# Turning all eight banks of a layer boundary on VectorE and moving them by DMA

**Profiler page.** How to read it: one execution, slowest core, us unless ns; L and a number is a source line. 1 busy time by engine, 2 the same in 40 slices (tenths; PEclk the granted TensorE clock), 3 DMA queues, 4 the chain that set the end, 5 groups by cost and what they waited for, 6 DMA issues and landing times.

```text
span 549.1 us, 6705 instructions
## 1 busy us (share of the span) xinstructions
PE 538.2 (98%) x2420; PEld 445.1 (81%) x2420; DVE 505.6 (92%) x544; ACT 442.2 (81%) x542; POOL 50.7 (9%) x26
## 2 busy tenths in 40 slices
PE   6999999999999999999999999999999999999995
PEld 4788888888888887888888888888888888888885
DVE  5999989899898987999998998898999999999997
ACT  6999988878876846787777787779889889889675
POOL 0000000000000000320000000220220220220453
PEclk9999999999999999999999999999999999999998
DMA  8999999999999999999999999978999999999222
GB/s 337 417 420 420 418 420 419 419 418 421 420 420 421 393 273 421 420 421 423 422 419 421 421 423 421 412 290 335 356 408 409 412 417 410 400 379 378 121 77 77
DMA packets 32193, 207.68 MB, mean 378 GB/s; under 512 B 3744, under 2 KB 4640, under 8 KB 7968
## 3 DMA queue, kind: packets, MB, share of 16 engines
q1 hardware_dynamic: 31440, 206.01, 92.9%
q10 hardware_dynamic: 720, 1.25, 0.6%
HBM read 203.57 MB, written 2.10 MB: 375 GB/s over the span
## 4 chain that ended last, share of the span: by engine, by line
PE 92%; DVE 3%; DMA 2%; issue 1%; ACT 1%; POOLq 0%; POOL 0%; DVEq 0%
PE bank L472 19%; PE bank L463 19%; PE bank L466 19%; PE bank L421 10%; PE bank L430 10%; PE bank L426 10%; DVE low L591 2%; DMA raw<-in_adj_t_dram 2%; PE bank L522 1%; PE bank L514 1%; DMA nodes<-in_x_dram 1%; DVE blocks L614 1%; ACT high L279 0%; DVE stat_low L598 0%; PE bank L486 0%
## 5 line engine op out<-in xcount | busy, mean ns | idle before, releaser
L591 DVE TENSOR_TENSOR low<-raw,high 128x2048 fp32r<-128x2048 f32 (+1 forms) x264 | 440.8, 1708 | 32.5 <-ACT high L279 15.6
L279 ACT ACTIVATE high<-raw 128x2048 fp32r<-128x2048 f32 x128 | 241.5, 1912 | 43.3 <-DMA raw<-in_adj_t_dram 30.8
L275 ACT ACTIVATE high<-raw 128x512 fp32r<-128x512 f32 (+1 forms) x136 | 136.2, 1003 | 23.6 <-DMA raw<-in_adj_dram 23.4
L472 PE MATMUL bank<-low,stat_high 128*128 128x512 f32 x508 | 137.5, 392 | 0.1
L463 PE MATMUL bank<-high,stat_low 128*128 128x512 f32 x508 | 135.9, 389 | 0.0
L466 PE MATMUL bank<-high,stat_high 128*128 128x512 f32 x508 | 135.9, 389 | 0.0
L463 PEld LDWEIGHTS bank<-high,stat_low 128*128 128x128 f32 x508 | 95.4, 188 | 20.0
L466 PEld LDWEIGHTS bank<-high,stat_high 128*128 128x128 f32 x508 | 95.4, 188 | 20.0
L472 PEld LDWEIGHTS bank<-low,stat_high 128*128 128x128 f32 x508 | 94.2, 188 | 19.2 <-DVE low L591 0.5
L421 PE MATMUL bank<-high,stat_high 128*128 128x512 f32 x248 | 79.1, 393 | 5.1 <-ACT high L275 5.1
L430 PE MATMUL bank<-low,stat_high 128*128 128x512 f32 x248 | 78.9, 393 | 0.0
(11 more groups left out here) (67 smaller groups left out, 138.4 us busy)
## 6 DMA issues: line engine op xcount, KB each, us to landing
raw<-in_adj_t_dram SPq DMA_DIRECT2D x128, 1024.0 KB, 11.8
raw<-in_adj_dram SPq DMA_DIRECT2D x61, 1024.0 KB, 14.1
nodes<-in_x_dram SPq DMA_DIRECT2D x7, 256.0 KB, 14.3
out_dram<-nodes SPq DMA_DIRECT2D x7, 256.0 KB, 2.0
raw<-in_adj_dram SPq DMA_DIRECT2D x3, 512.0 KB, 8.3
moved<-blocks SPq DMA_DIRECT2D x16, 96.0 KB, 6.4
raw<-in_adj_dram SPq DMA_DIRECT2D x2, 256.0 KB, 3.8
raw<-in_adj_dram ACTq DMA_DIRECT2D x2, 256.0 KB, 5.7
```

The lines of the kernel that those rows point to most:

```text
L275: act.activation(high[u % HIGHS][:, cols], raw[u % RAWS][:, cols], ACT.Copy, accum_out=row_parts[:, tile:tile + 1, h * HALF_BANKS + p])\
L279: act.activation(high[u % HIGHS][:, cols], raw[u % RAWS][:, cols], ACT.Copy)\
L472: mm = pe.matmul(psum[k][:, :], s_high[:, m, :], a_low[:, cols], start=False, stop=(g == GROUPS - 1 and m == GROUP - 1))
L591: dve.tensor_tensor(low[u % LOWS][:, cols], raw[u % RAWS][:, cols], high[u % HIGHS][:, cols].bitcast(fp32), ALU.subtract).then_inc(low_rea ...
```

**Timings so far.**

| What | Value |
|---|---|
| time, median of 3 runs (lowest to highest) | 550.79 us (550.51 to 550.97) |
| profiled execution: time, span | 550.91 us, 549.1 us |
| TensorE busy | 538.2 us, 98% |
| VectorE busy | 505.6 us, 92% |
| ScalarE busy | 442.2 us, 81% |
| loads and other transfers on the kernel's DMA queue | 206.01 MB, 92.9% of 16 engines |
| chain that ended last | TensorE 92%, VectorE 3%, DMA 2% |
| VectorE busy, 225 to 330 us | 101.29 of 105 us |
| VectorE busy, 400 to 420 us | 19.93 of 20 us |
| TensorE's waits of over 0.1 us | 5.1 us for the first high part, 0.7 us for one bank near the end |

**Task.**

```
out0 = evecs @ (exp(-evals * t)[:, None] * (evecs.T @ x))     # evecs = adj, 4096 x 4096; x is 4096 x 128
x    = layernorm(x + out0)
d    = rowsum(adj) ** -0.5
out1 = ((d[:, None] * adj * d[None, :]) @ x) @ W.T + b        # W is 128 x 128
out  = layernorm(x + out1)
```

**Change tried.** The second boundary no longer uses TensorE or ScalarE. VectorE turns all eight banks in 32 x 32 blocks, two first (into the freed `evac` buffers) and six later (into `blocks`), and 16 DMAs for each of the two batches carry the blocks to their partitions. The last two groups of the second product run banks 0 and 1 for both groups first, so that these two are complete twelve units before the pass ends. The residual is added from `moved` in SBUF; for banks 2 to 7 this now takes place in the third pass, one per group of eight units.

```diff
--- before.py
+++ after.py
@@ -71,6 +74,10 @@
     MOVES = QUADS * QUADS
     LAST_BANKS = [0, 4, 2, 3]
 
+    order_1 = [(g, k) for g in range(GROUPS - 2) for k in range(BANKS)]
+    order_1 += [(g, k) for g in (GROUPS - 2, GROUPS - 1) for k in range(TURNED)]
+    order_1 += [(g, k) for g in (GROUPS - 2, GROUPS - 1) for k in range(TURNED, BANKS)]
+    ends_1 = [PASS + order_1.index((GROUPS - 1, k)) for k in range(BANKS)]
     order = [(g, k) for g in range(GROUPS - 2) for k in range(BANKS)]
     order += [(g, k) for g in (GROUPS - 2, GROUPS - 1) for k in range(BANKS - PAIRED)]
     order += [(g, k) for k in range(BANKS - PAIRED, BANKS) for g in (GROUPS - 2, GROUPS - 1)]
@@ -90,6 +97,11 @@
     def loaded_count(u, p):
 
         return 16 * sum(loads(v) > p for v in range(u % RAWS, u + 1, RAWS))
+
+    def products_with(G):
+
+        pas, g = divmod(G, GROUPS)
+        return PASS + 1 + max(order_1.index((g, k)) for k in range(BANKS)) if pas == 1 else (G + 1) * BANKS
 
     def through(u, p=None):
 
@@ -110,9 +122,9 @@
         stat_low = [sb(f"stat_low{s}", [P, GROUP, C], fp32r) for s in range(STATS)]
         nodes = sb("nodes", [P, TILES, C])
         scaled = sb("scaled", [P, GROUP, C])
-        evac = [sb(f"evac{s}", [P, BANK]) for s in range(EVACS)]
+        evac = sb("evac", [P, EVACS, BANK])
         blocks = sb("blocks", [P, QUADS, MOVED, GROUP, BLOCK])
-        moved = sb("moved", [P, QUADS, MOVED, GROUP, BLOCK])
+        moved = sb("moved", [P, MOVED * BANK])
         identity = sb("identity", [P, P])
         small_sb = sb("small_sb", [P, TILES + 1 + 2 * C])
         t_eff = sb("t_eff", [P, 1])
@@ -188,15 +200,23 @@
 
         def turn_number(c):
 
-            return c if c < TURNED else c - BANKS + TURNED
+            return c if c < TURNED else c - 2 * BANKS + TURNED
 
         def evac_of(c):
-            return evac[turn_number(c) % EVACS]
+            return evac[:, turn_number(c) % EVACS, :]
+
+        def by_quads(ap, banks):
+            return ap.rearrange("p (q z m r) -> p q z m r", q=QUADS, z=banks, m=GROUP)
+
+        def block_batch(banks):
+
+            source = blocks if banks == MOVED else by_quads(evac[:, 0:banks, :].rearrange("p z n -> p (z n)"), banks)
+            return source, by_quads(moved[:, 0:banks * BANK], banks)
 
         def spectrum(g):
 
             if g == 1:
-                return evac[TURNED].rearrange("p (m c) -> p m c", m=GROUP)
+                return evac[:, TURNED, :].rearrange("p (m c) -> p m c", m=GROUP)
             return scaled[:, :, :]
 
         def tiles_of(g):
@@ -220,18 +240,19 @@
                 if pas == 0:
                     source = adj[s * P:(s + 1) * P, 0:UNIT]
                 else:
-                    row = s if pas == 1 else order[s][0] * BANKS + order[s][1]
+                    g, k = (order_1 if pas == 1 else order)[s]
+                    row = g * BANKS + k
                     source = adj_t[row * P:(row + 1) * P, :]
                 for p in range(0, loads(u), 2 if u < SHARED else 1):
                     cols = part(p, loads(u))
                     sp.dma_start(raw[u % RAWS][:, cols], source[:, cols]).then_inc(raw_loaded[u % RAWS][p], 16)
 
-            def move_blocks(quads):
-                sp.wait_ge(blocks_turned, MOVED)
+            def move_blocks(banks, quads):
+                source, target = block_batch(banks)
                 for q in quads:
                     for a in range(QUADS):
-                        sp.dma_start(moved[a * BLOCK:(a + 1) * BLOCK, q].rearrange("p z m r -> p (z m r)"),
-                                     blocks[q * BLOCK:(q + 1) * BLOCK, a].rearrange("p z m r -> p (z m r)"))\
+                        sp.dma_start(target[a * BLOCK:(a + 1) * BLOCK, q].rearrange("p z m r -> p (z m r)"),
+                                     source[q * BLOCK:(q + 1) * BLOCK, a].rearrange("p z m r -> p (z m r)"))\
                             .then_inc(blocks_moved, 16)
 
             for u in range(UNITS):
@@ -242,8 +263,23 @@
                     load_x(u // BANKS + 1)
                 if u == SMALL:
                     sp.dma_start(small_sb[:, :], small).then_inc(small_loaded, 16)
-                if u - PASS - RAWS in (2, 3):
-                    move_blocks(range(QUADS // 2) if u - PASS - RAWS == 2 else range(QUADS // 2, QUADS))
+                if u == PASS + RAWS + 2:
+                    sp.wait_ge(blocks_turned, MOVED)
+                    move_blocks(MOVED, range(0, HALF))
+                if u == PASS + RAWS + 3:
+                    move_blocks(MOVED, range(HALF, QUADS))
+                if u == 2 * PASS:
+                    sp.wait_ge(blocks_turned, MOVED + TURNED)
+                    sp.wait_ge(bank_read, BANKS)
+                    move_blocks(TURNED, range(0, HALF))
+                if u == 2 * PASS + 1:
+                    move_blocks(TURNED, range(HALF, QUADS))
+                if u == 2 * PASS + RAWS + 5:
+                    sp.wait_ge(blocks_turned, MOVED + BANKS)
+                    sp.wait_ge(bank_read, BANKS + TURNED)
+                    move_blocks(MOVED, range(0, HALF))
+                if u == 2 * PASS + RAWS + 6:
+                    move_blocks(MOVED, range(HALF, QUADS))
                 load(u)
             for k in range(BANKS - 1):
                 sp.wait_ge(result_ready, k + 1)
@@ -291,7 +327,7 @@
                 elif pas == 1:
                     act.wait_ge(bank_read, g + 1)
                 if G >= STATS:
-                    act.wait_ge(products_done, (G - STATS + 1) * BANKS)
+                    act.wait_ge(products_done, products_with(G - STATS))
                 source = scaled[:, :, :] if pas == 2 else spectrum(g) if pas == 1 else nodes[:, tiles_of(g), :]
                 act.activation(stat_high[G % STATS][:, :, :], source, ACT.Copy).then_inc(stat_high_ready, 1)
 
@@ -299,8 +335,6 @@
                 pas, k = divmod(c, BANKS)
                 if pas == 2:
                     act.wait_ge(products_done, ends[k] + 1)
-                elif pas == 1:
-                    act.wait_ge(products_done, PASS + LAST + k + 1)
                 else:
                     act.wait_ge(bank_done, k + 1)
                 if turn_number(c) >= EVACS:
@@ -356,24 +390,21 @@
             stat_high_part(GROUPS)
             split_high(PASS + 1)
             stat_high_part(GROUPS + 1)
-            for u in range(PASS + 2, PASS + LAST + HIGHS):
+            for u in range(PASS + 2, 2 * PASS + HIGHS):
                 split_high(u)
-                if u % BANKS == 5 and GROUPS + 1 < u // BANKS + 1 < 2 * GROUPS:
-                    stat_high_part(u // BANKS + 1)
-
-            for k in range(BANKS):
-                evacuate(BANKS + k)
-                if k == 3:
+                g = (u - PASS) // BANKS + 1
+                if u % BANKS == 5 and 1 < g < GROUPS - 1:
+                    stat_high_part(GROUPS + g)
+                if u == PASS + LAST - 4:
+                    stat_high_part(2 * GROUPS - 1)
+                if u == 2 * PASS + 1:
                     scale(0)
-                if k == 5:
+                if u == 2 * PASS + 3:
                     normalise(0).then_inc(normed, 1)
-                if k != 3:
-                    split_high(PASS + LAST + HIGHS + k - (k > 3))
-            split_high(2 * PASS + HIGHS - 1)
             for u in range(2 * PASS + HIGHS, ends[0] + HIGHS):
                 split_high(u)
                 g = (u - 2 * PASS) // BANKS + 1
-                if g < GROUPS - 1 and u % BANKS == 6:
+                if g < GROUPS - 1 and u % BANKS == (7 if g == 2 else 6):
                     scale(g)
                 if g < GROUPS - 1 and u % BANKS == 7:
                     normalise(g).then_inc(normed, 1)
@@ -447,14 +478,16 @@
 
             def bank_products(u, between=None):
                 pas, s = divmod(u, PASS)
-                g, k = order[s] if pas == 2 else divmod(s, BANKS)
+                g, k = order[s] if pas == 2 else order_1[s]
                 G = pas * GROUPS + g
                 if k == 0:
                     pe.wait_ge(stat_ready, G + 1)
-                if g == 0 and pas == 1 and k >= TURNED:
+                if g == 0 and pas == 2:
+                    pe.wait_ge(blocks_turned, MOVED + k + 1)
+                elif g == 0 and k >= TURNED:
                     pe.wait_ge(blocks_turned, k - TURNED + 1)
                 elif g == 0:
-                    pe.wait_ge(bank_read, (pas - 1) * BANKS + k + 1)
+                    pe.wait_ge(bank_read, k + 1)
                 s_high, s_low = stat_high[G % STATS], stat_low[G % STATS]
                 a_high, a_low = high[u % HIGHS], low[u % LOWS]
                 pe.wait_ge(high_ready, through(u))
@@ -529,14 +562,7 @@
                 last_row_bank(k)
                 if k in range(2, 2 + TURNED):
                     turn(k - 2)
-            for u in range(PASS, PASS + LAST):
-                bank_products(u)
-
-            bank_products(PASS + LAST)
-            for k in range(1, BANKS):
```

(104 more changed lines are left out.)

**Predicted.** The prediction took TensorE to bound the kernel around the second boundary: 550.8 us, less 4.2 us for the transposes, plus 2 us of TensorE waiting as VectorE's lead is used up, gives 548.6 us, range 546.2 to 553.0.

**Effect.** The edit cost 1.1% of the run time.

The changed kernel takes 556.79 us (median of 6 runs, 556.30 to 558.84) against 550.79 us: a ratio of 1.011, with a 95% interval of 1.0096 to 1.0125. It is 6.0 us slower. The profiled execution took 557.08 us with a span of 554.7 us, 5.6 us more than before.

The account below looks back on a forecast made before the run.

Parts of the forecast that it names:

- The saving: Second boundary: taking its 32 transposes off TensorE saves about 4.2 us of TensorE's time.
- some 6 us of lead left to VectorE after the boundary: After the second boundary VectorE keeps about 6 us of an estimated 10 us lead, having given up some 4 us.
- The stall per batch: Each batch of 16 transfers takes some 17 us against about 14 us for five units: up to 3 us stall.
- The step that failed: Third pass: 7 us of VectorE's lead used, up to 13 with both stalls, against 6 us; TensorE waits 2 us.
- The rival: Third pass: both stalls in full, VectorE sets the pass, TensorE waits about 7 us, 553.5 us; chance of slower 0.32.
- the 3 us of VectorE's waits on ScalarE: Second boundary: with ScalarE's eight copies gone, some 3 us of VectorE's waits on ScalarE go, against 5.6 us more work.

**Why the prediction was wrong.**

The prediction was 548.6 us, faster by 0.4%; the time is 556.8 us, slower by 1.1%, above the range of 546.2 to 553.0.

**The main cause.** The 32 DMA transfers that carry the turned blocks cost the whole loss of 6.0 us. The changed kernel without them took 550.8 us, as much as the kernel before; with them made but read by nobody it took 557.5 us (554.5 to 558.1). They share the queue and the DMA engines with the loads: each batch of 16 takes some 10.6 us or more to issue, and around the second batch, in the kernel in which nobody read them, the rate was 242 GB/s for 410 without them, with the DMA engines full, and ScalarE waited 8.2 us for raw units. In the changed kernel itself the first batch did the damage: its last transfer landed 18 us after the turn (327.9 to 346.1 us), VectorE stood 5.4 us, TensorE 7.2 us, and the restart, at a granted clock of 0.62 in the first 5 us, cost 2.1 us more.

**The saving was right.** The transposes were priced at 4.2 us; TensorE's units with them took 3.2 us for 2.72 without, eight times over, so 3.9 us. The estimate of some 6 us of lead left to VectorE after the boundary was fair as well: in the kernel before it was 3.7 us at unit 10 of the third pass and back at 9.9 us by unit 45.

**The stall per batch was mis-sized.** "Up to 3 us per batch" came from 17 us of issue and landing against five units of VectorE, some 14 us. The first wait was 5.4 us: issue and landing took 18.2 us (a landing 8 us and more, not the 6.4 us of the first boundary), and VectorE was through its five units in 12.9 us (327.9 to 340.8 us).

**The step that failed is where the stall was charged.** The prediction set the stalls against VectorE's lead in low parts (how long before TensorE needs a unit's low part it is ready), of which it left 6 us. They fell on another chain with less slack: residual add, statistics, scales, high part and low part of the first operand of the third pass. In the kernel before, the first add, the low part of the operand and the first product that needs it are

```profile
340.85 0.68 DVE L634 TENSOR_TENSOR nodes<-bank,nodes 128x512 f32<-128x512 f32 x1
...
356.58 0.68 DVE L598 TENSOR_TENSOR stat_low<-scaled,stat_high 128x512 fp32r<-128x512 f32 x1
```

```profile
360.75 1.08 PE L463 MATMUL bank<-high,stat_low 128*128 128x512 f32 x4
```

so the operand was ready at 357.3 us and TensorE asked for it at 360.75 us: 3.5 us of slack. The change draws on it three times: TensorE arrives 3.3 us earlier (at 357.4 us), thanks to the transposes it no longer makes; the first add comes 5.3 us later (at 346.17 us); and the chain from there is 2.0 us longer, with five low parts of units between its links where there were four. 3.3 + 5.3 + 2.0 - 3.5 = 7.1 us, and the trace shows 7.2, where the prediction had charged TensorE 2 us. The clock's 2.1 us were not in the sum at all: -3.9 + 7.2 + 2.1 = +5.4 us.

**The rival had the right sign and the wrong wait.** It said that the stalls come in full, VectorE sets the whole third pass, TensorE waits about 7 us, and the time is 553.5 us. That TensorE waited 7.2 us agrees by luck: in the changed kernel TensorE waited for no low part in the third pass, and with the transfers left out VectorE's work left a lead of 3.4 us or more. VectorE's 4.2 us of added work does not cost the time by itself. What the new order lacks is the slack in which the kernel before hides the transfers: that kernel, with the same 32 transfers added unread, took 551.1 us, no more than without. How far the added work and how far the order of the operands takes this slack was not told apart.

**Removing one wait does not remove the loss.** With the wait for the first batch taken away the kernel took 555.4 us, with the operand's chain shortened 558.6 us, with both 555.7 us. The loss moves from one batch to the other. In the changed kernel the second batch made VectorE wait only 0.9 us, with the shorter chain not at all, and in the two kernels that no longer waited for the first batch 5.6 and 3.9 us. VectorE came to that add 16.6 to 16.7 us after its last turn in each of the four kernels; the batch landed 17.5 and 15.6 us after it where VectorE had stood for the first batch, and 22.2 and 20.5 us after it where it had not. While VectorE stood, the loads, which wait for its low parts, stood too (8.5 and 9.7 us at the longest, for 3.9 and 4.7 us), and from 370 to 375 us the DMA share was 0.76 and 0.75, for 1.00 and 0.97. With both edits the lead went to 0.1 us, and TensorE waited in five places between 390 and 512 us. One more link with little slack is the low part of the operand of group 2, the third pass's third group of eight units: the change makes it behind the low part of the very unit that needs it first, and TensorE waited 1.65 to 1.8 us there in these three kernels and 2.9 us in the one with unread transfers; without the transfers the operand had 2.5 us to spare, in the kernel before 5.6 us.

**Where the 3.9 us went without the transfers.** That kernel only equals the one before: TensorE still waited 1.8 us for the first operand, its restart and two small waits near the end took about 1.3 us, and its profile is 0.8 us shorter (548.3 against 549.1 us), which the medians don't show. The wait of 1.8 us is there because the operand's chain loses its 3.5 us of slack even without the transfers: TensorE asks 3.2 us sooner, at 357.55 us, and the chain, which begins at 340.83 us as before, ends 2.0 us later, at 359.3 us. Of the 3 us of VectorE's waits on ScalarE that the prediction struck out, 1.35 us stayed.

What the Trainium skill says in "DMA: Bandwidth & Descriptors", section "Issuing engines are not separate DMA queues", is that the time to initiate a DMA is usually small relative to the DMA itself. The trace agrees for one transfer, 0.59 us of issue against 8.1 to 9.4 us from issue to landing in the first batch; but 16 in a row took 10.6 us, which is not small. The Trainium skill, in "VectorE: DVE Perf Modes", section "The three transpose paths", says that VectorE's transpose gives a 4 x 4 grid of 32 x 32 blocks, each turned by itself; the trace agrees as far as it goes: the kernel finishes the turn with 16 transfers per batch, one for each place of that grid.

Partly settled: around the second batch, with nobody reading it, the DMA engines were full, so the loads' delay there is time on these engines: 7.1 us of each for the transfers, and load packets of 472 ns for 329 beside them. No run put the transfers on another queue, so what that would change is open. The changed kernel with the two batches earlier, or its group-2 operand one unit earlier, was not tried either.

**What to carry to other kernels.**

Price a transfer that is added to a load queue by what it does to the loads behind it as well as by when its own data lands, and ask how much lead the consumers have at that place. When work is taken off the engine that sets the time, that engine comes sooner to its next operand: find the slack of that operand's chain first, for it is what the saving is drawn from. After one wait is removed, look for the next before the gain is booked; here the transfers cost some 3 to 7 us (by the ratios to the kernel before) whichever wait showed them.

**What the runs showed of the hardware.**

A wait of TensorE can cost more than its length: after 7.2 us idle the granted clock was 0.62 on the mean from 365 to 370 us, part of it at the level of 1.2 GHz and the rest at 2.4 GHz, and the next unit took 4.80 us for 2.72; after 2.9 us in one run four matmuls took 2.07 us for 1.07 (granted clock 0.79 from 405 to 410 us), while after waits of 1.6 to 2.05 us they took 1.2 us. And sixteen transfers of 96 KB within SBUF brought the DMA rate to 242 GB/s over 10 us, for 410 without them, while the DMA engines stayed full: a packet of 3 KB took 221 ns, one of 8 KB from HBM 472 ns beside them and 314 ns in an undisturbed stretch.
